# The parts that prepare cos and sin, queued one slot later in an attention kernel

### Which function is being tuned?

```python
# _L0_attn_ref: 16 heads of 64; queries in windows of 256, keys of this and the previous window
x = x + _layernorm(_L0_attn_ref(_layernorm(x), wq, wk, wv, wo))
...
# _L0_ffn_ref
real = jnp.einsum('bti,io->bto', x, jnp.cos(theta + theta_noise))
imag = jnp.einsum('bti,io->bto', x, jnp.sin(phi + phi_noise))
return jnp.sqrt(real * real + imag * imag)
...
x = x + _layernorm(_L0_ffn_ref(_layernorm(x), theta, phi, theta_noise, phi_noise))
```

### Which lines change?

The chunks are put into `later` at the end of slot 2 instead of slot 1. The slot at whose end the list is emptied at once, the residual is loaded and the next norm is queued stays slot 5, except in a period with two chunks (7 and 14), where it becomes slot 6. The order within a chunk, the transfers and the arithmetic are the same.

```diff
-        pend = []
+        pend, done = [], 5
...
-                if s == 1 and g > 0:
-                    for i in range((g - 1) * 16 // (NB - 2), min(g * 16 // (NB - 2), 16)):
+                if s == 2 and g > 0:
+                    chunks = range((g - 1) * 16 // (NB - 2), min(g * 16 // (NB - 2), 16))
+                    for i in chunks:
                         later += trig_chunk(i)
-                if s == 5:
+                    done = 5 if len(chunks) < 2 else 6
+                if s == done:
                     while later:
                         later.pop(0)()
                     load_res(g)
-                if s == (2 if last else 5) and NB > 1:
+                if s == (2 if last else done) and NB > 1:
                     later += ln_x()
```

### What did one profiled run look like?

How to read it: one execution, slowest core, us unless ns; L and a number is a source line. 1 busy time by engine, 2 the same in 40 slices (tenths; PEclk the granted TensorE clock), 3 DMA queues, 4 the chain that set the end, 5 groups by cost and what they waited for, 6 DMA issues and landing times.

```text
span 2677.2 us, 47088 instructions; the slowest of 8 cores (2659.3 to 2677.2 us)
## 1 busy us (share of the span) xinstructions
PE 2554.7 (95%) x16752; PEld 1547.1 (58%) x16752; DVE 1399.7 (52%) x2796; ACT 973.8 (36%) x2189; POOL 534.2 (20%) x676
## 2 busy tenths in 40 slices
PE   7899999999999998999999999999999999999998
PEld 6556565657565756565656566666654444444443
DVE  5544444444454544444545454444546466766675
ACT  4433242424242424242433333333434234433333
POOL 0112121222222222212222222121213111111111
PEclk9999999999999998999999999999999999999999
DMA  7112121212121212112121212121261655555563
GB/s 255 64 32 65 33 64 32 64 35 61 40 56 40 56 40 77 51 56 64 33 64 33 71 27 70 41 67 44 64 189 41 211 142 123 132 138 140 150 150 75
DMA packets 261654, 213.50 MB, mean 80 GB/s; under 512 B 178224, under 2 KB 227632, under 8 KB 260400
## 3 DMA queue, kind: packets, MB, share of 16 engines
q1 hardware_dynamic: 261424, 210.49, 29.0%
HBM read 117.64 MB, written 50.33 MB: 63 GB/s over the span
## 4 chain that ended last, share of the span: by engine, by line
PE 83%; DMA 5%; DVE 4%; issue 3%; POOL 2%; ACT 2%; SPq 1%; DVEq 0%; ACTq 0%; POOLq 0%
PE pb L907 19%; PE pb L292 18%; PE pb L367 13%; PE pb L333 12%; PE pb L432 7%; PE pb L509 6%; PE pb L473 5%; PE pb L703 3%; DMA r_sb<-thb 2%; PE pb L567 2%; DMA x<-r_sb 1%; POOL r_sb L394 1%; DVE stats L449 1%; SPq L59 1%; DMA r_sb<-phb 1%
## 5 line engine op out<-in xcount | busy, mean ns | idle before, releaser
L292 PE MATMUL pb<-xth,wreg 128*128 128x256 bf16 x3840 | 713.8, 278 | 0.0
L461 POOL TENSOR_SCALAR p_sb<-p_sb,stats 128x384 f32<-128x384 f32 (+2 forms) x512 | 357.2, 709 | 1377.6 <-DVE stats L457 821.1
L452 ACT ACTIVATE p_sb<-pb,stats 128x384 f32<-128x384 f32 (+2 forms) x512 | 287.4, 562 | 835.9 <-DVE stats L449 805.4
L292 PE MATMUL pb<-xtl,wreg 128*128 128x256 bf16 x1920 | 533.2, 278 | 0.0
L292 PEld LDWEIGHTS pb<-xth,wreg 128*128 128x128 bf16 x3840 | 381.6, 99 | 120.6 <-issue 70.2
L447 DVE TENSOR_TENSOR pb<-pb,mask_s 128x256 f32<-128x256 f32 (+1 forms) x512 | 209.9, 410 | 294.9 <-PE pb L432 294.7
L367 PE MATMUL pb<-wreg,aoh 128*128 128x512 bf16 x1024 | 309.8, 379 | 0.0
L333 PE MATMUL pb<-wreg,xth 128*128 128x512 bf16 x1024 | 305.0, 379 | 4.0 <-ACT q_sb L311 2.6
L432 PE MATMUL pb<-k_sb,q_sb 64*128 64x384 f32 (+2 forms) x1408 | 233.9, 433 | 74.7 <-ACT p_sb L452 74.7
L449 DVE TENSOR_REDUCE stats<-pb 128x1 f32<-128x384 f32 (+2 forms) x512 | 272.8, 533 | 54.6 <-DVE pb L447 2.3
L482 DVE COPY pt_sb<-pb 128x384 f32<-128x384 f32 (+2 forms) x256 | 135.4, 529 | 197.2 <-PE pb L473 196.9
(11 more groups left out here) (109 smaller groups left out, 3141.6 us busy)
## 6 DMA issues: line engine op xcount, KB each, us to landing
x_sb<-x SPq DMA_DIRECT2D x64, 512.0 KB, 5.3
r_sb<-x SPq DMA_DIRECT2D x32, 512.0 KB, 6.0
x<-r_sb SPq DMA_DIRECT2D x32, 512.0 KB, 2.7
wreg<-x SPq DMA_DIRECT2D x32, 512.0 KB, 7.7
y<-wreg SPq DMA_DIRECT2D x64, 256.0 KB, 2.7
trig<-o_sb SPq DMA_DIRECT2D x64, 128.0 KB, 2.0
sums<-o_sb SPq DMA_DIRECT2D x32, 256.0 KB, 3.4
wreg<-trig SPq DMA_DIRECT2D x4, 2048.0 KB, 19.8
```

What stands on the lines that cost most here:

```text
L292: e.matmul(bank[b][:, 0:256], a, r, start=s, stop=z)
L452: texp = ac.inc(lambda e, e2=e2, pu=pu, sc=sc: e.activation(pu, sc, AF.Exp, bias=stats[:, col + e2:col + e2 + 1], scale=1.0, accum_out=sta ...
L461: tok["p", e2, qs] = po.inc(lambda e, e2=e2, pu=pu: e.tensor_scalar(pu, pu, stats[:, col + 4 + e2:col + 5 + e2], 1.0, op0=ALU.mult, op1=AL ...
```

### What were the times without the change?

| | |
|---|---|
| time, median of 3 runs | 2694.57 us (2693.46 to 3006.41) |
| the profiled execution's own time | 2678.75 us |
| its span on the slowest core (core 1) | 2677.2 us (cores: 2659.3 to 2677.2) |
| PE busy | 2554.7 us, 95% |
| DVE busy | 1399.7 us, 52% |
| ACT busy | 973.8 us, 36% |
| POOL busy | 534.2 us, 20% |
| granted TensorE clock, mean by core | 0.980 to 0.984 |

### Did it help?

New time over old: 0.956, so faster.

The changed kernel takes 2574.31 us (median of 4 runs) against 2694.02 us before: the ratio is 0.956, with a 95% interval of 0.9538 to 0.9582. In some executions of most kernels here one die or both ran at a lower clock; the ratios, and the times given of the experiments, leave those out.

What follows compares the result with a forecast made beforehand. The prediction took TensorE to set the time through the sixteen attention periods. Of at most 72.7 us of its waits it took 61 us off the 2694.02 us before, predicting 2633 us, between 2608 and 2668.

Steps and rivals of the forecast that it cites:

- the angle load would not start later: Load of cos/sin angles: its queue waits only for the residual sum's store, so queueing its part later doesn't delay it.
- the wait on VectorE would go: VectorE before the angle addition: 14 waits of 6.9 us; moved three steps, it should mostly find its data there.
- the 9 us estimated: Move of VectorE's angle addition: three of a slot's five steps, some 9 us, with a slot taking 15.0 us.
- at most 72.7 us leave the path: TensorE before the score matmuls: its 72.7 us in 15 waits was the most the change could save, in 14 periods.
- 61 us were forecast: TensorE's waits before the score matmuls: about five sixths of the 72.7 us, 61 us, kept as the gain.
- the two periods with two chunks matter by a few microseconds either way: Periods with two chunks: fewer parts flushed at once, next norm ending in following slot 0; a few us either way.
- a sixth of the 72.7 us would stay: TensorE's waits: longest, 7.2 us, may leave a rest; sine's 1.28 us table load and 1.15 us work may cost anew.
- The way to a slower kernel: Score matmuls held 2 to 3 us more per period than saved, some 2730 us; chance of over 2% slower 0.04.

### Why was the prediction wrong?

The main cause of the gain is that VectorE no longer waits for the angles, the loaded blocks from which cos and sin are made: 96.6 us of wait on the slowest core before, 0.7 us after. The mask and maximum of the scores, and through them ScalarE's exp and TensorE's next matmuls, stand behind the addition of the angles in VectorE's queue. So the wait cost the kernel nearly microsecond for microsecond. In the periods 1 to 6 (a period is the work on one window of 256 rows) VectorE had waited 46.5 us, and these periods became 45.3 us shorter, 130.0 to 122.5 us each; in the periods 8 to 13 it had waited 35.7 us, and they became 35.8 us shorter.

Two kinds of experiment show it. With the addition left at its old place plus one of the five steps of a slot, 2.5 us of wait per period were left and the periods 1 to 6 took 124.9 us; with only the list of waiting work emptied a slot later in the two periods of two chunks, 5.5 us were left and they took 127.7 us. And with throwaway matmuls put where TensorE stood, its idle time in a period fell from 6.0 to 2.5 us and its granted clock stayed at 0.994 to 0.997, but VectorE still waited 8.2 us per period and a period still took 130.5 us.

Point by point:

- That the angle load would not start later (it waits for the store of the residual sum from the buffer that it overwrites), and that the wait on VectorE would go: right. The load is issued 5.2 us after the residual sum began in both kernels. The addition moved by 7.7 us (from 5.23 to 12.93 us after that sum's start), less than the 9 us estimated, and that was enough. (The estimate started from a period of 119.7 us, which is the one short period among those with one chunk; the other eleven took 127.0 to 130.7 us.)
- That at most 72.7 us leave the path: wrong, and this is the step that failed. TensorE's idle time before the score matmuls was taken as the whole loss, and 61 us were forecast, where 104.9 us left the profiled span. While TensorE stood, its granted clock also fell to half, its matmuls took 31.6 us longer in all, and these stand in the profile as busy. The size stood in the row of VectorE's own wait, 55.4 and 41.2 us, which the prediction read but did not use as the price.
- The prediction left TensorE's clock out. In the kernel before, the slower clock was not a second cost on top of VectorE's wait. With throwaway matmuls in TensorE's standstill the clock stayed at 0.994 to 0.997, and the time changed by only 0.33% (ratio 0.9967, 0.9944 to 0.999): TensorE then waited for ScalarE, whose work stood behind the late addition, and its attention matmuls began 7.13 us after the addition, against 7.40 us before. The slower clock is a cost of its own where nothing is late: in the changed kernel with TensorE alone held 66.3 us, its matmuls took 30.1 us longer and the span grew by 97.1 us.
- That the two periods with two chunks matter by a few microseconds either way: mis-sized. Without the part of the change that empties the list of waiting work after slot 6 there, and not after slot 5, the changed kernel took 22 to 24 us more, 10.8 and 10.4 us of it in those two periods; with that part alone the kernel before gained 12.6 us (0.5%, between 0.2 and 0.7%). Where seven parts of the list were emptied at once after slot 5, ScalarE waited 4.9 us for a store and TensorE 5.3 us for ScalarE.
- That a sixth of the 72.7 us would stay, as a rest of the waits and a new cost of the sine: wrong in the main. The waits before the score matmuls fell to 1.0 us; those before the attention matmuls rose from 3.0 to 8.1 us, and whether the sine is behind that was not looked into.
- The way to a slower kernel, by later bursts on VectorE and ScalarE: it didn't come. VectorE and ScalarE do the same work later, and the granted clock was 0.997 to 0.998.

In the profiled spans the 12 periods with one chunk give 45.3 + 35.8 = 81.1 us (1 to 6, and 8 to 13), against 82.2 us that VectorE had waited in them, and the periods 7 and 14 give 15.2 + 11.7 = 26.9 us; the period 15 gives 1.9 us, and the changed kernel reached its first mark 5.1 us later. That is 104.8 of the 104.9 us. The medians differ by 15 us more; the executions behind them have no trace, and this was not broken down.

### What carries over to other kernels?

When a wait sits in the queue of an engine that feeds the busiest one, price it first by the wait in that queue and not by the busiest engine's idle time, here 96.6 against 72.7 us: the rest of the loss hid in slow work that counts as busy. To test whether idle time and a lowered clock are themselves the loss, fill the standstill with throwaway work and see whether the time moves. Comparing cores of one execution tells what one more microsecond of wait costs, but not which engine's wait is the cause. A consumer of a load belongs in the queue where its data is there; the issue of the load can stay where it is.

### What did the runs show of the hardware?

The clock of TensorE fell with short stops in an otherwise full kernel: a hold of 4.6 us (1145.9 to 1150.5 us of the kernel before) was followed by a granted clock of 0.50 at 1152 to 1154 us, and in one of 7.2 us (1014.9 to 1022.1 us) it fell to half at about 1018 us and stayed there until 1028 us, so for some 6 us of matmuls. The Trainium skill, "TensorE: Matmul & The Clock Gate", section "Loop structure matters more than you think", says that a long wait for a DMA between matmuls makes the clock drop to half. The trace agrees, though most holds here end with another engine's work that stands behind such a DMA, and are short: 0.50 after 4.6 us. Not expected was that keeping the clock up by throwaway work bought next to nothing in the kernel before (0.33%), because the same late data held the next engine as well.
